# Four fused graph-attention layers: products of split halves in two steps, fp32 scores, other vector steps and listed orders

**Trace summary.** How to read it: one execution, slowest core, us unless ns; L and a number is a source line. 1 busy time by engine, 2 the same in 40 slices (tenths; PEclk the granted TensorE clock), 3 DMA queues, 4 the chain that set the end, 5 groups by cost and what they waited for, 6 DMA issues and landing times.

```text
span 254.1 us, 6129 instructions; the slowest of 8 cores (251.8 to 254.1 us)
## 1 busy us (share of the span) xinstructions
PE 226.4 (89%) x2164; PEld 212.1 (83%) x2164; DVE 179.2 (71%) x674; ACT 187.6 (74%) x475; POOL 152.1 (60%) x187
## 2 busy tenths in 40 slices
PE   6698679966999999999999999999999989899770
PEld 6697569955899989998999999899889978798660
DVE  3258999888843552731384549999999989969674
ACT  2897996989989649879386867954976998965420
POOL 2798773788478976693257420443166965569522
PEclk9799759999799999999999999999999999999997
DMA  6994050272000140010000000000000000001002
GB/s 162 265 256 147 5 120 4 74 166 77 3 21 3 44 123 3 0 44 0 1 3 0 4 0 3 0 4 0 3 0 3 6 0 3 0 3 43 22 22 83
DMA packets 10654, 10.90 MB, mean 43 GB/s; under 512 B 768, under 2 KB 10496, under 8 KB 10496
## 3 DMA queue, kind: packets, MB, share of 16 engines
q1 hardware_dynamic: 10624, 10.50, 15.1%
HBM read 9.45 MB, written 1.05 MB: 41 GB/s over the span
## 4 chain that ended last, share of the span: by engine, by line
PE 35%; ACT 28%; DVE 15%; POOL 14%; issue 3%; DMA 3%; POOLq 0%; DVEq 0%; ACTq 0%
PE bank L751 19%; ACT e L1001 5%; PE bank L889 5%; DVE bank L1067 4%; ACT xn L973 3%; ACT p L1006 3%; PE bank L815 3%; POOL hT L734 2%; POOL rstd L690 2%; ACT xT L961 2%; ACT xn L982 2%; DVE p L1063 2%; PE bank L925 2%; DMA stage<-in_L_gnn_WcT 2%; POOL xT L724 2%
## 5 line engine op out<-in xcount | busy, mean ns | idle before, releaser
L1067 DVE CUSTOM_DVE_ANT_0 bank<-bank,bias 128x128 f32<-128x128 f32 x152 | 38.8, 326 | 14.5 <-PE bank L908 11.5
L1001 ACT ACTIVATE e<-bank,neg_max 128x128 f32<-128x128 f32 x128 | 35.7, 433 | 3.5 <-DVE neg_max L1067 3.5
L751 PE MATMUL bank<-xT,w_w 128*128 128x256 f32 x240 | 32.7, 286 | 1.3 <-DVE xT L1063 0.8
L724 POOL TENSOR_TENSOR xT<-xn,xT 128x512 fp32r<-128x512 f32 x20 | 25.7, 1290 | 9.9 <-ACT xT L961 9.9
L751 PEld LDWEIGHTS bank<-xT,w_w 128*128 128x128 f32 x240 | 29.7, 189 | 1.8 <-ACT p L1006 0.9
L751 PE MATMUL bank<-w_o,xT 128*128 128x256 f32 x192 | 28.8, 299 | 1.9 <-ACT xn L973 1.7
L689 POOL TENSOR_SCALAR var_eps<-mean_var 128x2 f32<-128x2 f32 x24 | 6.8, 283 | 39.1 <-DVE mean_var L1107 38.4
L751 PEld LDWEIGHTS bank<-w_o,xT 128*128 128x128 f32 x192 | 25.4, 197 | 2.7 <-issue 1.9
L718 POOL TENSOR_TENSOR x<-x,rows_all 128x512 f32<-128x512 f32 x16 | 20.6, 1288 | 9.2 <-PE bank L815 8.0
L889 PE MATMUL bank<-w_w,hT 128*128 128x256 f32 x192 | 25.7, 283 | 0.0
L751 PE MATMUL bank<-xT,w_q 128*128 128x256 f32 x144 | 25.1, 299 | 0.6 <-ACT xT L961 0.3
(11 more groups left out here) (95 smaller groups left out, 583.8 us busy)
## 6 DMA issues: line engine op xcount, KB each, us to landing
stage<-in_L_gnn_w SPq DMA_DIRECT2D x8, 256.0 KB, 3.6
rows_all<-in_rows SPq DMA_DIRECT2D x1, 1536.0 KB, 11.4
x<-in_x SPq DMA_DIRECT2D x4, 256.0 KB, 5.0
out<-x SPq DMA_DIRECT2D x4, 256.0 KB, 2.2
adj<-in_adj SPq DMA_DIRECT2D x4, 128.0 KB, 7.3
stage<-in_L_gnn_WcT SPq DMA_DIRECT2D x2, 256.0 KB, 3.5
stage<-in_L_gnn_Wo SPq DMA_DIRECT2D x2, 256.0 KB, 3.6
stage<-in_L_gnn_wq SPq DMA_DIRECT2D x1, 256.0 KB, 5.2
```

Source lines behind the costliest of these rows:

```text
L724: nc.gpsimd.tensor_tensor(xT[s][:, 1], full(s), xT[s][:, 0].bitcast(F32), ALU.subtract).then_inc(rest_ready.sem, 1)
L751: last = mm(dst, *pair, start=n == m == c == 0, stop=n == len(PAIRS) - 1 and c == C - 1, skip_group_check=True)
L1001: last = activation(e[:, item(s, l, i) % E_RING, g, :], by_block(u)[:, g], ACT.Exp, scale=-1.0, bias=neg_max[turn(s, l)][:, b, n:n + 1])
L1067: return V.tensor_tensor_reduce(out=scores, in0=scores, in1=mask, op0=ALU.add, op1=ALU.min, scale=-scale, scalar=GREATEST, accum_out=neg)
```

**Starting point.**

- median of 3 runs: 257.55 us (255.48 to 257.87)
- profiled execution, slowest core: span 254.1 us
- spans of the 8 cores: 251.8 to 254.1 us
- mean granted clock of the cores: 0.954 to 0.971
- TensorE busy: 226.4 us (89%), 2164 matmul records
- VectorE busy: 179.2 us (71%)
- ScalarE busy: 187.6 us (74%)
- GpSimd busy: 152.1 us (60%)
- chain that ended last: PE 35%, ACT 28%, DVE 15%, POOL 14%, issue 3%, DMA 3%

**Computes.**

```python
# x (64, 128, 256), adj (64, 128, 128) int32; the four layers run one after another
# L0: 8 heads of 32, then an MLP
nx = _ln(x, ln1_g, ln1_b)
q, k, v = nx @ wq + bq, nx @ wk + bk, nx @ wv + bv          # in heads
bias = where(adj > 0, 0.1 * adj * adjf, -inf)
out = softmax(q @ k.T / sqrt(HD) + bias) @ v
x1 = x + (out @ wo + bo)
x = x1 + gelu(_ln(x1, ln2_g, ln2_b) @ w1 + b1) @ w2 + b2    # w1 256 x 1024, w2 1024 x 256
# L1: two rounds, one head of 128
for n in range(2):
    q, kk = x @ Wq[n].T + bq[n], x @ Wk[n].T + bk[n]
    attn = where(adj == 0, 0, softmax(where(adj == 0, -1e10, q @ kk.T / SCALE)))
    x = layer_norm(x + (attn @ x) @ Wc[n].T, ln_g[n], ln_b[n])
# L2: 8 heads of 32
q, k, v = x @ Wq + bq, x @ Wk + bk, x @ Wv + bv             # in heads
h = softmax(where(adj == 0, -inf, q @ k.T / sqrt(HD))) @ v
x = layer_norm(h @ Wo + bo + x, gamma, beta)
# L3: one head of 256
sc = where(adj == 0, -inf, (x @ Wq) @ (x @ Wk).T / sqrt(D))
x = layer_norm(x + (softmax(sc) @ (x @ Wv)) @ Wo + bo, gamma, beta)
```

**Change tried.** Every product of halves becomes two entries in TensorE's queue: the eight matmuls that need only the high half, and four (named with a 2: k2, h2, ...) that need the low half; other work may stand between them. Queries and keys are stored once in fp32, and S is one pass of fp32 matmuls over 32 rows in place of three passes. The bias of the first layer is one square, one line (steep and below) and a minimum, in place of four operations; the per-row flag for a row without edges is replaced by a comparison of the row's maximum when its sum is inverted, and the `gate` step of GpSimd goes. VectorE now makes the variance plus epsilon and the negated mean, GpSimd only the power and one product. `centre` and `rescale` are one step for each of the two graphs. The greedy choice and its constants are gone: each engine's order is a list written out, and the modelled times, which now only hand out banks and fillers, have new values. Lists and unchanged surroundings are cut.

```diff
+HALVED = ("k", "q", "v", "o", "h", "y", "qk", "u")
...
-    "PE": {"T": (436, 601), "k": (1434, 1599), "q": (1434, 1599), "v": (1434, 1599), "S": (1490, 1620), "P": (436, 601), "O": (298, 463),
-           "o": (1434, 1599), "h": (1434, 1599), "y": (1434, 1599), "qk": (1434, 1599), "S1": (444, 609), "P1": (218, 383),
-           "u": (1434, 1599), "A": (864, 1029), "w_mm": (1728, 1893)},
-    "ACT": {"T_hi": (487, 590), "T_full": (478, 600), "apply": (990, 1100), "k_hi": (715, 835), "q_hi": (715, 835), "v_hi": (496, 605), "v_mid": (528, 640),
+    "PE": {"T": (436, 601), "k": (956, 1121), "q": (956, 1121), "v": (956, 1121), "S": (1500, 1630), "P": (436, 601), "O": (298, 463),
+           "o": (956, 1121), "h": (956, 1121), "y": (956, 1121), "qk": (956, 1121), "S1": (444, 609), "P1": (218, 383),
+           "u": (956, 1121), "A": (864, 1029), "w_mm": (1728, 1893), **dict.fromkeys(("k2", "q2", "v2", "o2", "h2", "y2", "qk2", "u2"), (478, 643))},
...
-EARLIER = {'A': -222845, 'O': 52487, 'O_out': -4011, 'P': 117894, 'P1': 7915, 'P1_out': 315497, 'P_hi': -373, 'P_lo': 144547, 'S': -866348, 'S1':
...
+ORDER = {
+    "SP":
...
+    "PE":
+        "T.0.0 q.0.0 T.1.0 k.0.0 k2.0.0 q2.0.0 v.0.0 S.0.0 S.0.0.1 S.0.0.2 S.0.0.3 v2.0.0 T.2.0 k.1.0 q.1.0 k2.1.0 q2.1.0 v.1.0 S.1.0 P.0.0 "
+        "v2.1.0 S.1.0.1 S.1.0.2 S.1.0.3 P.0.0.1 P.0.0.2 P.0.0.3 q.2.0 k.2.0 O.0.0 k2.2.0 q2.2.0 O.0.0.1 T.3.0 O.0.0.2 P.1.0 S.2.0 S.2.0.1 "
...
+    def halved(name, s, l, i, high, low, *deps):
+
+        return op(name + "2", s, l, i, op(name, s, l, i, high, *deps), low)
...
-        rstd = op("rstd", s, l, 0, op("stats", s, l, 0, x))
+        rstd = op("rstd", s, l, 0, op("stats", s, l, 0, x), ("consts", 0, 0, 0))
         if l in RESCALED:
-            return op("rescale", s, l, 0, rstd, op("centre", s, l, 0, ("stats", s, l, 0), ("load_rows", 0, 0, 0)))
+            centred = [op("centre", s, l, b, ("stats", s, l, 0), ("load_rows", 0, 0, 0)) for b in range(B)]
+            return [op("rescale", s, l, b, rstd, centred[b]) for b in range(B)]
         nx = op("apply", s, l, 0, rstd)
-        return op("affine", s, l, 0, nx, ("load_rows", 0, 0, 0)) if l == 3 else nx
...
-        k = op("k", s, l, 0, x, *ready[f"k{l}"], nth("S", 2, N_ITEMS - 1))
-        q = op("q", s, l, 0, x, *ready[f"q{l}"], nth("S", 2, N_ITEMS - 1))
-        v = op("v", s, l, 0, x, *ready[f"v{l}"], nth("O", 2, N_ITEMS - 1))
-        op("k_hi", s, l, 0, k)
-        op("q_hi", s, l, 0, q)
+        k = halved("k", s, l, 0, *x, *ready[f"k{l}"], nth("S", 2, N_ITEMS - 1))
+        q = halved("q", s, l, 0, *x, *ready[f"q{l}"], nth("S", 2, N_ITEMS - 1))
+        v = halved("v", s, l, 0, *x, *ready[f"v{l}"], nth("O", 2, N_ITEMS - 1))
+        keys, queries = op("k_out", s, l, 0, k), op("q_out", s, l, 0, q)
         op("v_hi", s, l, 0, v)
-        keys = op("k_lo", s, l, 0, ("k_hi", s, l, 0))
-        queries = op("q_lo", s, l, 0, ("q_hi", s, l, 0))
         values = op("v_low", s, l, 0, op("v_mid", s, l, 0, op("v_rest", s, l, 0, ("v_hi", s, l, 0))))
         for j in range(N_ITEMS):
-            op("S", s, l, j, *((keys, queries) if j == N_ITEMS - 1 else (k, q)), ("S", s, l, j - 1) if j else nth("S", 1, N_ITEMS - 1), nth("P", 2, N_ITEMS - 1))
+            op("S", s, l, j, keys, queries, ("S", s, l, j - 1) if j else nth("S", 1, N_ITEMS - 1), nth("P", 2, N_ITEMS - 1))
         outs = []
...
+    while len(start) < len(after):
+        heads = [turns[e][at[e]] for e in HOP if at[e] < len(turns[e])]
+        op = min((o for o in heads if not missing[o]), key=soonest)
+        t = soonest(op)
+        if t >= never:
             raise ValueError("no bank comes free")
...
-        qT = [sb(f"qT{n}", [P, 2, C, R], F32R) for n in range(2)]
+        qT = [sb(f"qT{n}", [P, C, R], F32) for n in range(2)]
         v = [sb(f"v{n}", [P, B, H, 1 + 3 * HD], BF16) for n in range(2)]
-        kT = [sb(f"kT{n}", [P, 2, C, R], F32R) for n in range(2)]
+        kT = [sb(f"kT{n}", [P, C, R], F32) for n in range(2)]
...
-                    chain.link(nc.gpsimd.tensor_scalar(var_eps[s][:, :], mean_var[s][:, :, 1], EPS, None, ALU.add))
                     power = nc.gpsimd.tensor_tensor(rstd[s][:, :], var_eps[s][:, :], minus_half[:, :], ALU.pow)
                     if l in RESCALED:
                         power.then_inc(rstd_ready.sem, 1)
                     else:
                         chain.link(power)
-                        for b in range(B):
-                            last = nc.gpsimd.tensor_scalar(shift[s][:, b:b + 1], mean_var[s][:, b, 0:1], rstd[s][:, b:b + 1], -1.0, ALU.mult, ALU.mult)
-                        last.then_inc(rstd_ready.sem, 1)
-                elif name == "gate":
-                    pool.wait_ge(*inverted.at(("p_inv", s, l, 0)))
-                    pool.wait_ge(*edged.at(("edges", s, 0, 0)))
-                    nc.gpsimd.tensor_tensor(rinv1[s][:, :], rinv1[s][:, :], has_edge[s][:, :], ALU.mult).then_inc(gated.sem, 1)
+                        nc.gpsimd.tensor_tensor(shift[s][:, :], neg_mean[s][:, :], rstd[s][:, :], ALU.mult).then_inc(rstd_ready.sem, 1)
...
-            def product(regions, low):
-
+            def product(op, regions, low):
+
+                rest = op[0].endswith("2")
+                if rest:
+                    pe.wait_ge(*low)
                 for n, (a, b_) in enumerate(PAIRS):
-                    if a:
-                        pe.wait_ge(*low)
+                    if rest != (a == 1):
+                        continue
                     for m, (dst, X, W, turned) in enumerate(regions):
                         for c in range(C):
...
+            def begun(op, high, *names):
+
+                if op[0].endswith("2"):
+                    return (op[0][:-1], *op[1:])
+                pe.wait_ge(*high)
+                if first_of[op[0], op[2]] == op:
+                    weights(*names)
+                enter(op)
+                return op
...
-                        pe.wait_ge(*hi_taken.at(("k_hi", s, l, 0)))
-                        pe.wait_ge(*hi_taken.at(("q_hi", s, l, 0)))
+                        took(("k", s, l, 0))
+                        took(("q", s, l, 0))
                         for h in range(HC):
                             enter(("S", s, l, h))
-                        for m, (a, k) in enumerate(PAIRS):
-                            if m:
-                                took((" kq"[m], s, l, 0))
-                            for g in range(B * C):
-                                b, c = g // C, g % C
-                                for h in range(HC):
-                                    q = slice(h * HD, (h + 1) * HD)
-                                    last = mm(by_block(("S", s, l, h))[:, g], qT[n][q, a, c, b * P:(b + 1) * P], kT[n][q, k, c, b * P:(b + 1) * P],
-                                              start=m == g == 0, stop=m == 2, skip_group_check=True)
+                        for g in range(B * C):
+                            b, c = g // C, g % C
+                            for h in range(HC):
+                                q = slice(h * HD, (h + 1) * HD)
+                                last = mm(by_block(("S", s, l, h))[:, g], qT[n][q, c, b * P:(b + 1) * P], kT[n][q, c, b * P:(b + 1) * P],
+                                          start=True, stop=True, skip_group_check=True)
...
-                elif name in ("q_hi", "k_hi"):
+                elif name in ("q_out", "k_out"):
                     u = (name[0], s, l, 0)
-                    dst = (qT if name == "q_hi" else kT)[turn(s, l)][:, 0]
+                    dst = (qT if name == "q_out" else kT)[turn(s, l)]
                     read(u)
                     for c in range(C):
                         last = activation(dst[:, c], halves(u)[:, c], ACT.Identity, bias=cols[f"b{name[0]}{l}"][:, c:c + 1])
-                    last.then_inc(hi_taken.sem, 1)
+                    taken_by(u, last)
...
+                elif name in ("square", "floor"):
+                    dve.wait_ge(*adj_in[s].at(("load_adj", s, 0, 0)))
+                    a = adj[s][:, :, :]
+                    if name == "square":
+                        V.scalar_tensor_tensor(out=edge[s][:, :, :], in0=a, scalar=0.1 / SCALE_HD, in1=a, op0=ALU.mult, op1=ALU.mult).then_inc(squared.sem, 1)
+                    else:
+                        V.tensor_scalar(bias[s][:, :, :], a, STEEP, BELOW, ALU.mult, ALU.add).then_inc(floored.sem, 1)
                 elif name == "bias":
 
-
-                    dve.wait_ge(*adj_in[s].at(("load_adj", s, 0, 0)))
-                    if first_of[name, l] != op:
-
-                        dve.wait_ge(bias_ready.sem, bias_ready.count[op] - 1)
-                    a, d, m = adj[s][:, :, :], bias[s][:, :, :], edge[:, s % 2]
-                    V.tensor_scalar(m, a, 0.0, None, ALU.max)
-                    link(V.tensor_scalar(d, a, 0.0, MASKED, ALU.is_le, ALU.mult))
```

(43 more changed lines are left out.)

**After the run.** Run time went down by 5.3%.

The new kernel takes 243.35 us (median of 4 runs, 241.65 to 243.61) against 257.0 us for the kernel before (median of 4). The ratio is 0.947, with an interval of 0.942 to 0.953. The profiled execution took 241.8 us on its slowest core, against 254.1.

A forecast was written before the change was run, and what follows sets the result against it. TensorE was taken to bound the middle and chains between engines the ends. Gains of 3 us (start), 1 (tail), 3 (lists) and 1.5 (clock) sum to 8.5 us off 257.55: 249 us, range 241 to 256.

The forecast's parts named there:

- parted products: TensorE's products, run in steps of eight and four so a late low half no longer blocks the queue: almost nothing in the middle.
- the saturated middle: 96 to 192 us, TensorE busy 95 of 96 us at full clock, other work always at hand: almost no gain expected.
- Removed work: Work leaving the chain at the ends (subtractions, bias, GpSimd's epsilon and a shift): 3 us at the start, 1 us at the tail.
- Making the first layer's bias: VectorE's 1.31 us on the chain at the start, of which almost all was to go; counted within the start's 3 us.
- An S: Scores on TensorE: 32 fp32 records taking about 1.5 us, against 1.52 us in 48 records; nothing gained over the eight S.
- The feared case: Scores: if 32-row fp32 matmuls do not overlap, eight S cost 18 us more, gains pay 8.5, kernel takes 267 us.
- New lists: Engine orders at the two ends: an estimated 3 us of the 23.5 us that TensorE stands there.
- the clock: TensorE's clock of 0.88 up to 64 us: an estimated 1.5 us comes back with fewer pauses.

**Why the prediction was right, and which steps of it were not.**

The forecast was 249 us, in a range of 241 to 256, as a sum of 8.5 us off 257.55. Measured were 243.35 us, 13.65 us below the 257.0 of before. Direction and range held; the gain was undersized by 5 us, because the sum put parted products and the saturated middle at nothing. That the total still fell into the range owes something to the range's width of 15 us.

The main cause of the measured outcome is that each product's four low matmuls became an entry of their own in TensorE's queue, together with orders fitted to that freedom. With the new arithmetic kept, the old orders and no parting, the kernel took 253.35 us (ratio 0.988). With the new lists and no parting it took 255.59 us (0.996), and only with both 243.35 us (0.947). So it is not one or the other. With lists searched afresh for each case the parted form took 238.12 us and the unparted one 249.52 us: 11.4 us for the parting, and 2.2 points (0.988 to 0.966) for fitted orders without it. Each case was searched once, so the 11.4 us could hold some luck of a search. But the gain has a place: between the first start of the MLP's second product and the last one-head product, the kernels with whole products took 170.6 to 176.6 us (171.0 the kernel before, 170.6 with the old orders, 172.8 with searched lists, 176.6 with the new ones), and the two with parted products and one-pass scores 164.6 and 165.6 us, as medians over the cores. (With parted products and three-pass scores it was 169.7 us.)

Step by step:

- Parted products were to gain almost nothing, since TensorE is busy 95 of 96 us in the middle and other work was always at hand. This is the step that failed. The middle, from the first start of the MLP's second product to the last one-head product, went from 171.0 to 164.6 us in the new kernel. With the searched lists it was 172.8 us with whole products and 165.6 us with parted ones: 7.2 us of the 9.0 between the median spans of the two profiled executions. Another 2.3 us lay ahead of the middle, and the tail was 0.2 us longer.
- The wait that parting removes looked small. The trace before shows 1.4 us of weight loads waiting for the low half that GpSimd makes, but in an order made for whole products. What such an order had to give up to keep the waits short is in no list of waits. When the search had to keep products whole, its kernel had 6.8 us of waits for low halves against 0.6 us, and all waits of the weight loads were 31.3 us against 22.9 us.
- That TensorE is busy for 95 of 96 us says what it does there, not how long the work takes. Its matmul records overlap, and fillers count as busy: between 96 and 224 us they were 12 records and 2.7 us before, and 2 records and 0.4 us after. The four S of the second eight-head layer lie in the middle too, at 0.39 us less each.
- Removed work was to give 3 us at the start and 1 us at the tail. Nearly right, as a sum and in its places: all new arithmetic under the old orders gave 3.0 us by the medians (256.37 to 253.35), 1.2% by the ratio, with 2.1 us at the start and 0.7 us at the tail. It was put down in part to the wrong work. Making the first layer's bias was to go almost whole, but three of its four steps stay (1.13 us a stream where nothing slows them, against 1.42). The chain before also had four subtractions of k in a row (0.76 and 0.87 us), and not two. With the scores in three passes again, that gain shrank to 0.4%, so the lighter mask, epsilon, shift, `centre` and `rescale` steps gave about 1 us, and the fp32 scores about twice that.
- An S, one product of queries with keys, was to cost TensorE in fp32 what three passes did, about 1.5 us. It takes 1.17 us in place of 1.56. The feared case, matmuls of 32 rows that don't overlap (267 us), didn't come.
- New lists were to give 3 us at the two ends, and the clock 1.5. The term for the lists was too small: with products whole, the searched lists brought the first product with the MLP's second weight from 72.1 to 64.7 us, and lost 2.2 us behind it. Orders and parting together took the gain from 1.2% to 5.3%, some 10.5 us of 257. The mean clock of the cores, 0.954 to 0.971 before, is 0.969 to 0.992 after.

What the sum missed besides is that the terms don't add. The fp32 scores were worth 0.8% under the old orders and 5.1 points where orders were fitted to parted products (251.97 us with three passes, 238.12 us with one, each with lists searched for it). With three passes TensorE stood 8.7 us for the subtractions of q and k, and its clock was lower: 0.949 to 0.98 over the cores, against 0.988 to 0.995. Over the cores of that one run the span goes with the clock, 244.5 us at 0.98 and 250.1 us at 0.949, or about 1.8 us for each hundredth. By that slope and the mean clocks of 0.962 and 0.993 the clock's share of the loss is an estimated 6 us of 14 at most, as a core that waited longer may show both in its clock and in its span; 3 us are the passes themselves, and the rest is waits. No run parts this loss into its shares.

The Trainium skill, page "TensorE: Matmul & The Clock Gate", section "HAM oscillation — how this bites in real kernels", describes matmuls that run at half rate after TensorE has waited for data. The trace agrees: after a wait of 2.04 us for the subtraction of k, the clock was 0.50 from 28 to 32 us, and an S took 2.66 us in place of 1.56.

**What to carry to other kernels.**

Where an in-order queue holds work that starts in pieces, give each piece its own entry before reordering: the parting was worth 11 us with fitted orders, while fitted orders without it gave 2.2% of the time. A short list of waits doesn't bound what this brings, since the order before was made to avoid them. Test a change of arithmetic in the orders that it will run in, and with lists of its own: the fp32 scores were worth 0.8% under the old orders and 5.1 points under fitted ones, and three-pass scores took 258.11 us in lists made for one pass and 251.97 us in their own.

**What the runs showed of the hardware.**

- Sixteen fp32 matmuls of 32 rows leave 32 records and take 1.17 us, 37 ns a record, four heads on four groups of 32 rows; three passes of split halves took 1.56 us for 48 records. One fp32 pass is the cheaper form here, before its saved subtractions are counted.
- A wait can cost more than itself. With three-pass scores and searched lists TensorE was busy 1.96 us from 24 to 28 us and stood 2.04 us in one wait for k's subtraction; then the clock was 0.50 from 28 to 32 us, and the 12 matmuls of a product with `w_v` took 2.91 us, against 1.68 us at full clock. The sum of the waits alone doesn't tell: the searched kernels with parted and with whole products, with 22.9 and 31.3 us of weight-load waits, both held 1.00 from 32 to 224 us on their slowest cores. No run tried one wait alone.
- In the kernel before, the same VectorE step took 0.29 us in one stream and 1.38 us in another; the long one ran while GpSimd had two 128 x 512 steps, 2.63 us from 22.02 us on, and the short one beside a GpSimd step of 128 x 2. That GpSimd's step is the cause was not tried. VectorE's timeline before (start, length):

```profile
16.74 0.29 DVE L1086 TENSOR_SCALAR bias<-adj 128x256 f32<-128x256 int32 x1
...
22.14 1.38 DVE L1086 TENSOR_SCALAR bias<-adj 128x256 f32<-128x256 int32 x1
```
